# Weight preparation shared out anew between GpSimd and VectorE, and two loads and the last pair of heads moved

### What is the reference?

```python
x = x + tanh(g_xattn[0]) * L0_xattn(layernorm(x), ctx, ctx, gamma)   # 8 heads; q, k, v channel-wise, softmax over 256
x = x + tanh(g_ffn[0]) * L0_ffn(layernorm(x), w1, w2)                # ternary weights, quantised rows, exact Gelu
x = x + tanh(g_xattn[1]) * L1_xattn(layernorm(x), ctx, ...)          # decayed sums, one summary row per sequence
x = x + tanh(g_ffn[1]) * L1_ffn(layernorm(x), Wg, W1, W2, W3, A*, B*)# top 2 of 8 low-rank experts, silu

def weight_quant(w):                       # for w1 (1024, 256) and w2 (256, 1024)
    scale = 1.0 / clip(mean(abs(w)), 1e-5, None)
    return clip(round(w * scale), -1.0, 1.0) / scale
```

### What does the change do?

The ternary weights are now made of two operations on GpSimd (scale and add the rounding constant; subtract it) and one clamp on VectorE, behind the rounding; the low halves of W1 and W3 go from GpSimd to VectorE. The loads of w1 and w2 go from ScalarE's queue to SyncE's, w1 behind the pack of tile 1 and w2 behind that of tile 2, and the absolute sums of w1 and w2 behind the first maxima and behind exponential 15. On TensorE the first chunk's first product goes ahead of the last pair of heads, and on ScalarE its two Gelus ahead of the last two exponentials; the second half's denominators and numerators stay ahead of the second product but go behind both turned hidden rows, and its factors behind the second product. On VectorE the second half's inversion and addition move back.

```diff
...
            "A2": (FT, ER), "B1": (2, F), "B3": (2, F), "B2": (2, D)}
 
 HIGH_POOL, HIGH_ACT = ("A1", "A3", "W1", "W3", "B1", "B3"), ("B2", "W2", "A2")
-LOW_POOL, LOW_DVE = ("W1", "W3"), ("A1", "A3", "B1", "B3", "W2", "A2", "B2")
+LOW_DVE = ("A1", "A3", "W1", "W3", "B1", "B3", "W2", "A2", "B2")
 
 BF16_ONES = struct.unpack("<f", struct.pack("<I", 0x3F803F80))[0]
 
...
                 sp.dma_start(v_in[:, 2 * j:2 * j + 2, :], t["values_dram"][j]).then_inc(sem(f"v_in{j}"), 16)
 
 
-            def store_parts(T):
-                for k in (1, 0):
-                    parts_ready(sp, k, T)
-                    sp.dma_start(parts_dram[T, 3 * k:3 * k + 3].rearrange("t r l -> r t l"), parts[:, T, 3 * k:3 * k + 3, :]
-                                 ).then_inc(sem(f"parts_out{T}"), 16)
+            def store_parts(T, k):
+                parts_ready(sp, k, T)
+                sp.dma_start(parts_dram[T, 3 * k:3 * k + 3].rearrange("t r l -> r t l"), parts[:, T, 3 * k:3 * k + 3, :]
+                             ).then_inc(sem(f"parts_out{T}"), 16)
 
 
             def load_ones():
...
             for T in range(2, TILES):
                 load_rows(T)
             load_ones()
-            store_parts(0)
+            store_parts(0, 1)
+            store_parts(0, 0)
             load_pack(sp, 0, range(0, 3))
             sp.dma_start(ident[:, :], t["ident_dram"]).then_inc(sem("ident_in"), 16)
-            store_parts(1)
-            load_pack(sp, 1, range(6))
+            store_parts(1, 1)
+            store_parts(2, 1)
+            store_parts(1, 0)
+            load_pack(sp, 1, range(3))
+            store_parts(2, 0)
+            load_pack(sp, 1, range(3, 6))
             load_values(0)
-            store_parts(2)
+            load("w1")
             load_pack(sp, 2, range(6))
-            store_parts(3)
+            for k in (1, 0):
+                store_parts(3, k)
             load_values(1)
+            load("w2")
             load_pack(sp, 3, range(6))
             for n in ("Win", "Wout"):
                 sp.dma_start(t[n][:, :, :], t[n + "_dram"]).then_inc(prep("in_linear"), 16)
...
             t["ternary"](pool, 1)
             t["high_half"](pool, "W3")
             copy_values(3)
-            t["low_half"](pool, nc.gpsimd, "W1")
-            t["low_half"](pool, nc.gpsimd, "W3")
 
 
         def scalar(act):
...
             nc.scalar.activation(t["expd"][:, :], t["g"][:, 5:6], ACT.Exp, scale=-1.0).then_inc(sem("expd"), 1)
             normalize(1)
             load_pack(act, 0, range(3, 6))
-            for n in ("w1", "w2"):
-                act.dma_start(t["nat"][n][:, :, :], t[n + "_dram"]).then_inc(prep("in_" + n), 16)
             normalize(2)
             kvs_turned()
             normalize(3)
+            copy_maxima(0)
             absolute_sum(0)
-            copy_maxima(0)
-            absolute_sum(1)
 
 
             def exponentials(first, end):
...
                         at_least(act, sem("pv_done"), i // 4 - PROBS // 4 + 1)
                     nc.scalar.activation(probs[:, i % PROBS, :, :].rearrange("p a q -> p (a q)"),
                                          s2[:, place_of_head[i] % 3, :], ACT.Exp, scale=SCALE).then_inc(sem("exp_done"), 1)
+                    if i == 15:
+                        absolute_sum(1)
                     if at == PER_TILE - 6 and m + 1 < TILES:
                         copy_maxima(m + 1)
                     if i % 8 == 3 and i >= 11:
...
                 eng.wait_ge(prep("high_pool"), HIGH_POOL.index(n) + 1)
             else:
                 eng.wait_ge(prep("high_act"), HIGH_ACT.index(n) + 1)
-            ops.tensor_tensor(t[n + "_lo"], nat[n][:, :, :], t[n + "_hi"], ALU.subtract).then_inc(prep("low_pool" if n in LOW_POOL else "low_dve"), 1)
+            ops.tensor_tensor(t[n + "_lo"], nat[n][:, :, :], t[n + "_hi"], ALU.subtract).then_inc(prep("low_dve"), 1)
 
 
         def high_half(pool, n):
...
         def ternary(pool, j):
             w, out = nat[("w1", "w2")[j]][:, :, :], t[("w1T", "w2T")[j]]
             pool.wait_ge(prep("inverse_mean"), j + 1)
-            nc.gpsimd.tensor_scalar(w, w, tmp[:, 8 + j:9 + j], 1.0, ALU.mult, ALU.min).then_inc(prep("clamped"), 1)
-            pool.wait_ge(prep("clamped"), 2 * j + 1)
-            nc.gpsimd.tensor_scalar(w, w, -1.0, ROUND, ALU.max, ALU.add).then_inc(prep("clamped"), 1)
-            pool.wait_ge(prep("clamped"), 2 * j + 2)
-            nc.gpsimd.tensor_scalar(out, w, -ROUND, 1.0, ALU.add, ALU.mult).then_inc(prep("ternary"), 1)
+            nc.gpsimd.tensor_scalar(w, w, tmp[:, 8 + j:9 + j], ROUND, ALU.mult, ALU.add).then_inc(prep("rounded"), 1)
+            pool.wait_ge(prep("rounded"), 2 * j + 1)
+            nc.gpsimd.tensor_scalar(out, w, -ROUND, 1.0, ALU.add, ALU.mult).then_inc(prep("rounded"), 1)
 
         t["ternary"] = ternary
         attend = attention(nc, t, ctx)
...
                     token_chain(e, CT + 2)
                     spread(e)
 
-            exponentials(0, HEADS_ALL)
+            exponentials(0, HEADS_ALL - 2)
             act.wait_ge(att("v_copied"), TILES)
             hidden(0, 0)
+            hidden(0, 1)
+            exponentials(HEADS_ALL - 2, HEADS_ALL)
             copy_pv(2 * TILES - 1)
-            hidden(0, 1)
             split("B2")
             center(1)
             split("W2", "A2")
...
                 V.reciprocal(tmp[:, 8 + j:9 + j], dst[:, :]).then_inc(prep("inverse_mean"), 1)
 
 
+            def ternary_clamped(j):
+                out = t[("w1T", "w2T")[j]]
+                dve.wait_ge(prep("rounded"), 2 * j + 2)
+                V.tensor_scalar(out, out, 1.0, -1.0, ALU.min, ALU.max).then_inc(prep("ternary"), 1)
+
+
             def low_half(n):
                 t["low_half"](dve, V, n)
 
...
                 begin_factors(0)
                 rounded(0)
                 x_turned(0)
-                for n in ("A1", "A3", "B1", "B3"):
+                ternary_clamped(1)
+                for n in LOW_DVE[:6]:
                     low_half(n)
                 hidden_scaled(0, 0)
-                invert(1)
                 hidden_scaled(0, 1)
                 for j in range(CT):
                     hidden_turned(0, j)
                 y_out(0, 0)
-                add(1)
+                invert(1)
                 y_out(0, 1)
                 first_factors(0)
                 add_first(0)
+                add(1)
                 stats(lambda j: xrow(0, j), 0, "mv2")
                 dve.wait_ge(prep("in_last_layer"), 48)
                 for n in ("gamma", "beta"):
...
                     split_maxima(n // HEADS)
                 if n in (18, 26):
                     inverse_mean((n - 18) // 8)
+                if n == 24:
+                    ternary_clamped(0)
             first_chunk()
             experts_chunk(0, 1)
             experts_chunk(1, None)
...
 
 
             def low_ready(*names):
-                for order, done in ((LOW_POOL, "low_pool"), (LOW_DVE, "low_dve")):
-                    last = max((order.index(n) + 1 for n in names if n in order), default=0)
-                    at_least(pe, prep(done), last)
+                pe.wait_ge(prep("low_dve"), max(LOW_DVE.index(n) + 1 for n in names))
 
             PARTS = ((0, 0), (1, 0), (0, 1))
 
...
             turn_nums(0, 1)
             pairs(22, 23)
             turn_factors(0)
-            pairs(23, 31)
+            pairs(23, 30)
             turn_xq(0)
-            pairs(31, 32)
+            pairs(30, 31)
             pe.wait_ge(prep("ternary"), 1)
             up(0, 0)
             up(0, 1)
+            pairs(31, 32)
+            turn_hidden(0, 0)
             pairs(32, 34)
+            turn_hidden(0, 1)
             turn_dens(1)
             turn_nums(1, 0)
             turn_nums(1, 1)
-            turn_hidden(0, 0)
-            turn_factors(1)
-            turn_hidden(0, 1)
             pe.wait_ge(prep("ternary"), 2)
             second_product(0, 0)
             second_product(0, 1)
+            turn_factors(1)
             turn_z(0)
             route(0)
             turn_xq(1)
```

### Where does the old version spend its time?

One profiled execution on the slowest core, in us unless ns is written; L12 is line 12 of the kernel. 1 busy time (PEld: TensorE's weight loads), 2 busy tenths in 40 slices (PEclk: granted clock), 3 DMA queues, 4 the chain that ended last, 5 costly groups with the idle time before them and its releaser, 6 DMA issues. The chain is left out here.

```text
span 267.8 us, 4270 instructions; the slowest of 8 cores (264.0 to 267.8 us)
## 1 busy us (share of the span) xinstructions
PE 188.4 (70%) x1560; PEld 125.9 (47%) x1562; DVE 179.5 (67%) x391; ACT 98.5 (37%) x200; POOL 125.4 (47%) x149
## 2 busy tenths in 40 slices
PE   0065057688689845881039878989859599999995
PEld 0051013233242312450036456977747458888884
DVE  5779268694478887979974718878966536345651
ACT  7212046584445751900602662334213041242400
POOL 4568250299999986031521006945621101655500
PEclk9999999995789985786555799999997759999999
DMA  5399456799910200000000000000000010000001
GB/s 144 99 206 285 121 176 185 183 275 310 354 62 5 70 19 2 0 0 0 1 0 0 2 0 0 4 0 2 1 2 0 0 39 2 0 2 1 4 0 40
DMA packets 9635, 17.39 MB, mean 65 GB/s; under 512 B 1725, under 2 KB 6142, under 8 KB 9358
## 3 DMA queue, kind: packets, MB, share of 16 engines
q1 hardware_dynamic: 8910, 14.57, 18.9%
q10 hardware_dynamic: 704, 2.56, 3.9%
HBM read 14.89 MB, written 2.16 MB: 64 GB/s over the span
## 5 line engine op out<-in xcount | busy, mean ns | idle before, releaser
L493 DVE TENSOR_REDUCE neg_max<-bank 128x4 f32<-128x1024 f32 x32 | 37.7, 1219 | 19.3 <-PE bank L518 19.2
L434 ACT ACTIVATE probs<-bank 128x512 f32<-128x512 f32 x64 | 35.1, 598 | 25.9 <-PE bank L518 24.9
L518 PE MATMUL bank<-pack 64*128 64x256 bf16 x256 | 28.0, 336 | 21.5 <-DMA pack<-parts_scratch 10.0
L1494 PE MATMUL bank<-first,halves 128*128 128x256 bf16 x336 | 39.4, 273 | 1.6 <-ACT first L960 1.6
L1494 PEld LDWEIGHTS bank<-first,halves 128*128 128x128 bf16 x336 | 33.0, 98 | 5.8 <-issue 1.8
L1494 PE MATMUL bank<-early,halves 128*128 128x256 bf16 x216 | 33.2, 314 | 2.3 <-DVE first L1126 2.3
L859 POOL TENSOR_TENSOR first<-first,early 128x256 f32<-128x256 f32 x14 | 11.9, 850 | 43.2 <-DVE first L1126 28.5
L518 PEld LDWEIGHTS bank<-pack 64*128 64x128 bf16 x256 | 10.9, 106 | 43.4 <-DMA pack<-parts_scratch 10.5
L1126 DVE TENSOR_TENSOR first<-first,bank 128x256 f32<-128x256 f32 x28 | 11.6, 417 | 25.5 <-ACT first L960 17.4
L1494 PEld LDWEIGHTS bank<-early,halves 128*128 128x128 bf16 x216 | 22.8, 112 | 10.3 <-DVE first L1126 4.1
L582 PE MATMUL bank<-probs,values 128*32 128x256 f32 x256 | 23.6, 447 | 1.5 <-ACT rest_of L407 1.3
(11 more groups left out here) (207 smaller groups left out, 325.4 us busy)
## 6 DMA issues: line engine op xcount, KB each, us to landing
pack<-parts_scratch SPq DMA_DIRECT2D x21, 128.0 KB, 3.1
first<-in_L_ffn_w_dram ACTq DMA_DIRECT2D x2, 1024.0 KB, 10.4
first<-in_L_ffn_W_dram SPq DMA_DIRECT2D x2, 896.0 KB, 10.4
spare<-in_L_ffn_B_dram SPq DMA_DIRECT2D x2, 896.0 KB, 15.8
parts_scratch<-early SPq DMA_DIRECT2D x8, 192.0 KB, 3.6
rows<-in_rows_dram SPq DMA_DIRECT2D x4, 256.0 KB, 4.9
pack<-in_L_ffn_W_dram SPq DMA_DIRECT2D x1, 896.0 KB, 17.9
pack<-in_L_ffn_A_dram SPq DMA_DIRECT2D x1, 896.0 KB, 9.8
```

Of the source, the lines that this page charges most:

```text
L434: nc.scalar.activation(probs[:, i % PROBS, :, :].rearrange("p a q -> p (a q)"), s2[:, place_of_head[i] % 3, :], ACT.Exp, scale=SCALE).then ...
L493: nc.vector.tensor_reduce(neg_max[:, T % 2, :, h, :, 0], s1[:, 2 * (n % 2):2 * (n % 2) + 2, :].rearrange("p b (m l) -> p b m l", m=2), AX. ...
L518: return nc.tensor.matmul(out, pack[rows, T, side, h, k * P:(k + 1) * P], pack[rows, T, 1 - side, h, :], start=True, stop=True)
L1494: last = mm(out, lhs[a], rhs[b], start=start and i == k == 0, stop=stop and 3 * i + k == n - 1, skip_group_check=True)
```

### What were the times without the change?

| | before |
|---|---|
| time, median of 3 runs | 268.66 us (268.2 to 273.01) |
| profiled execution: its own time, span of the slowest core | 269.49 us, 267.8 us |
| spans of the 8 cores | 264.0 to 267.8 us |
| busy: TensorE, VectorE, ScalarE, GpSimd | 188.4, 179.5, 98.5, 125.4 us |
| w1 and w2 (1024 KB each): from issue to landing, median | 10.4 us |

### What did the forecast say?

Two stretches were taken to decide: attention's wait for its second tile and the change-over to the first feed-forward chunk. 268.7 - 4 - 6 + 5 + 3.3 + 1.2 gave about 268.2 us; predicted 268 us, range 261 to 273.

### What happened to the run time?

Slower: a run takes 4.2% more time than it did.

| | before | changed |
|---|---|---|
| time, median | 269.5 us (268.2 to 273.0, 4 runs) | 280.4 us (279.2 to 284.0, 4 runs) |
| ratio | | 1.0415, 95% interval 1.0341 to 1.0489 |
| profiled execution: its time, span of the slowest core | 269.49 us, 267.8 us | 284.03 us, 282.3 us |
| spans of the 8 cores | 264.0 to 267.8 us | 268.7 to 282.3 us |
| GpSimd busy | 125.4 us | 93.2 us |

The account below looks back on a forecast made before the run.

Parts of the forecast that it names:

- the second pack comes about 6 us sooner: Attention, second tile: with w1 and w2 issued behind the pack, most of TensorE's 8.59 us wait goes, about 6 us.
- attention then runs about 4 us earlier: Attention: the shorter pack wait, less about 2 us for ScalarE's w1 wait and absolute sum, leaves some 4 us.
- the likeliest case: Whole kernel: the summed gains and costs nearly cancel, about 268.2 us; within 2% had chance 0.56.
- the way it could end slower: Attention: moved loads delay later packs and rows of maxima, reordering costs its full 5 us: 274 us; slower, chance 0.18.
- both waits on GpSimd go and x is quantised about 6 us earlier: Change-over to first feed-forward chunk: GpSimd's 7.15 us low halves and VectorE's 3.90 us centring stop holding it, 6 us gained.
- VectorE's added work (low halves of W1 and W3, a clamp) takes about 5 us of it back: Before the first scaled hidden row: low halves cost VectorE 3.95 us, a clamp about 1 us; 5 us in the sum.
- the second half's denominators and numerators, put between the turned hidden rows and the second product, cost 3.3 us, and the inversion 1.2 us: First chunk: TensorE's new order costs 3.3 us; the inversion behind the first y on VectorE's path, over 1 us.

### Why was the prediction wrong?

It forecast 268 us, no real change; the kernel took 280.4 us, 4% more. Two things make that up, of about equal size. Moving the loads of w1 and w2 (and with them the stores of parts and the absolute sums) alone took the kernel from 269.1 to 275.6 us. The new order of the last pair of heads and the first chunk costs 5.2 us (4.5 by the ratios to the kernel before): with that order put back the changed kernel took 275.2 instead of 280.4 us. The third part, less work on GpSimd and more on VectorE, is worth nothing: alone it took 269.4 us.

**That the second pack comes about 6 us sooner: right.** TensorE's wait for it fell from 8.6 to 3.3 us, and it began the second tile 6.7 us earlier. But the two loads had shared the DMA engines with the stores ahead of the pack's load, on which SyncE's queue stood for 9.6 us, and not with that load: it was issued at 27.45 us, when both had landed. The stores were put in another order as well, and no run parts the two changes. (A tile's pack holds the bf16 parts from which TensorE forms its scores.)

**That attention then runs about 4 us earlier: this step failed, by 11 us.** The addition that closes attention's first half came at 95.4 us instead of 88.2 (medians of eight cores), 7.2 us later. The sum charged the moved loads with ScalarE's wait for w1 and one absolute sum, about 2 us. That was the wrong wait: ScalarE had its sum done on every core 1.2 to 3.5 us before TensorE let it start on the exponentials. The sum left out of the likeliest case, and named only as the way it could end slower, that each tile sends a 16 KB row of maxima into its pack, and TensorE can't go on without it. The moved w1 and the next pack were issued right ahead of the first row, and w2 right behind it, and TensorE stood for that row for 6.60 us; and as SyncE's queue was now ahead of its old schedule, the expert weights stood around the second row, and TensorE stood for 9.21 us. During both the DMA engines were busy 97% of the time or more. TensorE's waits for these rows grew from 3.4 to 15.8 us on the slowest cores and from 5.0 to 13.7 us on average. Less the 4.4 us gained on packs that is 4.3 us, of the 5.4 us by which the addition came later on average.

Most of the rest was no wait but slower work. From the first exponential to the addition TensorE was busy for 41.5 us instead of 40.2, at a mean granted clock of 0.83 instead of 0.88. For single cores the clock decides more: with the loads alone moved, two cores waited alike for rows (14.8 and 15.1 us), and the one at a clock of 0.78 began its addition 4.1 us after the one at 0.91 and was the slowest of the eight. The forecast had no term for this. Whether the waits bring the lower clock about isn't shown.

With w1 and the weights kept behind the first two rows, and w1's absolute sum behind eight exponentials, the same moved loads took 268.9 us. That shows that the 6.5 us came from what the loads met, and not from moving them as such. It also shows that the 4 us weren't to be had by this alone: the exponentials began 5.3 us earlier, and longer waits for packs and rows (2.8 us) and slower work (2.6 us, at a clock of 0.82) used it up. Holding the weights alone, with w1 in front, left the time at 280.1 us (276.5 to 281.7), although the second row's wait went; how the 6.5 us divide between w1, w2 and the weights stays open. That the rows are issued by ScalarE and the weights by SyncE didn't part them: the Trainium skill, "DMA: Bandwidth & Descriptors", section "Issuing engines are not separate DMA queues", says that DMAs of either engine run on the same 16 engines and interleave, and this trace agrees, with 9.21 us of waiting for 16 KB.

**That both waits on GpSimd go and x is quantised about 6 us earlier: right, a little too large.** From the addition to turned x it took 4.6 us less (13.7 to 9.1). The centring that the forecast went by fell from 3.90 to 0.62 us on the slowest core alone; on the other seven it had taken 0.62 us all along, and operations just ahead of it had been held up instead. On all eight the scaling of the inverted denominators, ahead of the addition, took 3.6 to 5.8 us beside GpSimd's work and takes 0.49 us now, but TensorE was the later one there. The Trainium skill, "SBUF — State Buffer", section "SBUF: two separate sides", says that a VectorE operation in a two-port mode or with two inputs in SBUF and one of GpSimd shut each other out: the first to start holds the shared port pair for its whole instruction. The trace fits that, 5.77 against 0.49 us for the scaling on the slowest cores (kernel before, changed kernel); which mode it ran in is not in the trace.

```profile
80.31 5.77 DVE L459 TENSOR_SCALAR early<-inverse,gain 128x512 f32<-128x512 f32 x1
...
86.27 0.49 DVE L462 TENSOR_SCALAR early<-inverse,gain 128x512 f32<-128x512 f32 x1
```

**That VectorE's added work (low halves of W1 and W3, a clamp) takes about 5 us of it back: right, 4.6 us.** They bar the scaling of the hidden rows, which began 4 us after the last Gelu on the slowest core, and TensorE stood for 12.0 us.

**That the second half's denominators and numerators, put between the turned hidden rows and the second product, cost 3.3 us, and the inversion 1.2 us: right on six cores, too small on the two slowest.** From scaled row to y it was 2.9 us more (medians, 8.8 to 11.7) and from y to the statistics 1.3 us more, 4.2 us against the forecast's 4.5. But on the two slowest of the eight cores the stretch from scaled row to y took 16.1 us: there TensorE had the lower clock while it did this work (0.57 and 0.61 between 121 and 136 us, against 0.84 on four others), which had become the path. The time is that of the slowest core, so such a core can set it.

### What carries over to other kernels?

Before a large load is moved, list the small transfers that some engine can't go on without, and see what will be queued around each of them at its new time. A queue that runs ahead of its old schedule moves everything behind it as well. A wait removed early is worth only what the next waits leave of it: look for the following transfer on the same path before counting it. The kernel's time is that of its slowest core, so compare the waits and the granted clock core by core before you trust an explanation found on one. And work that fills an idle engine for nothing in one order becomes the path in another, so put independent work where its engine waits, not between the last input and the product.

### What did the runs show of the hardware?

GpSimd's operation with a minimum or maximum in it was slow: scale and minimum on 128x2048 float32 took 7.17 us, maximum and add 7.09 us (kernel before), but scale and add on the same shape and types takes 1.97 us (changed kernel):

```profile
71.46 7.17 POOL L813 TENSOR_SCALAR first<-first,tmp 128x2048 f32<-128x2048 f32 x1
78.71 7.09 POOL L815 TENSOR_SCALAR first<-first 128x2048 f32<-128x2048 f32 x1
...
51.89 1.97 POOL L816 TENSOR_SCALAR first<-first,tmp 128x2048 f32<-128x2048 f32 x1 [19.11 <-DVE tmp L1376]
```

The granted clock of TensorE at the same work, 121 to 136 us of the changed kernel, differed between cores of one execution: 0.84 on one core and 0.57 on another (third column from the right), after 12.03 us of standing still on both. TensorE was busy for 10.05 and 13.87 us.

```profile
121.00:136.00 15.00, 10.05 (x76) 6.67 (x76) 8.64 (x22) 0.89 (x2) 1.70 (x2) 0.84 0.00 0
...
121.00:136.00 15.00, 13.87 (x72) 9.12 (x73) 4.54 (x10) 0.89 (x2) 2.16 (x3) 0.57 0.00 0
```

Both cores started from the lower level (1.2 GHz) at about 121 us and worked without a gap until they were granted the higher one (2.4 GHz), the first between 123 and 124 us, the second not before 133 us. Denominators and numerators took 1.93 and 1.96 us on the first of these cores, at the higher level, and 3.54 and 3.76 us on the second, at the lower one.
